# Moving norm work between passes, a later token refill and another landing place for one weight slab

### What does this kernel compute?

```python
x = x + 0.5 * ffn(layernorm(x))
x = x + attn(layernorm(x))          # 8 heads of 128, causal; rms norm with gamma inside
x = x + 0.5 * ffn(layernorm(x))

def ffn(x):                          # hidden 4096
    lt = x[:, 1:17]                  # 16 tokens make per-sequence weights
    even, odd = lt[:, ::2], lt[:, 1::2]
    m1 = (even[:, :4, :, None] * odd[:, :4, None, :]).reshape(B, H, D)
    m2 = (even[:, 4:, :, None] * odd[:, 4:, None, :]).reshape(B, D, H)
    h = gelu(x @ (W1 + scale * m1).T + b1)
    return h @ (W2 + scale * m2).T + b2
```

### What does the change do?

Four things change.

- For the turn to attention, the 16 squares stand in 12 first-layer slots in place of 16, GpSimd's 14 sums come one by one behind the residual adds of pass 0 and not in front of them, and the sums of squares, variances and roots move to later slots: the first half tile into pass 0's second layer, the second into pass 1's.
- For the turn to the next sequence, the second half tile's squares, sums and root move from the end of pass 0 into pass 1's second layer; the root inside pass 1's first layer is gone.
- The refill of the second tile's tokens at the start of the next sequence is asked for in pairs behind the steps of pass 0's second layer, and those who read the tokens wait for each chunk by itself.
- At the program's start, slab 1 lands in two unused stretches of the arena, not in the two f32 buffers, and slab 2 waits for slab 0's conversion.

```diff
         def f32_half(feed, half):
+            if feed == (0, "f1", 1):
+                return arena[:, 12288 + 4096 * half: 16384 + 4096 * half].bitcast(F32)
             return F_ahead if feed[1:] == ("f2", 1) and half == 0 else F[half]
...
             elif st == "f1":
-                for c in range(CC):
-                    e.wait_ge(g[f"xl{c}"].sem, g[f"xl{c}"].at((seq, n0 // NT)))
+                e.wait_ge(g[f"xl{cc}"].sem, g[f"xl{cc}"].at((seq, n0 // NT)))
...  TensorE, side()
-                if ti == 1 and p == 0 and a[0] == "at":
-                    for n, half in ((a, 0), (b, 1)):
-                        if slot == 34 + 7 * half:
-                            ln_squares_sum(*n, half)
-                            ln_mean(*n)
-                if ti == 1 and p == 0 and a[0] == "f1":
+                if ti == 1 and a[0] == "at":
+                    if (p, slot) == (0, 47):
+                        ln_squares_sum(*a, 0)
+                        ln_mean(*a)
+                    if (p, slot) == (1, 33):
+                        ln_squares_sum(*b, 1)
+                        ln_mean(*b)
+                if ti == 1 and a[0] == "f1":
                     if 36 <= slot < 44:
-                        ln_square(*a, slot - 36)
-                    if 50 <= slot < 58:
-                        ln_square(*b, slot - 50)
-                    if slot in (45, 53):
-                        ln_mean(*norms[slot == 53])
+                        ln_square(*norms[p], slot - 36)
+                    if slot == 45:
+                        ln_mean(*norms[p])
...  ScalarE
-                            if p == 1 and n == 0 and norms is not None and norms[0][0] == "f1":
-                                ln_rstd(*norms[1])
...
-                if ti == 1 and p == 0 and a[0] == "at":
-                    if slot < 8:
-                        square_ahead((st, seq), ti, *a, slot)
-                    elif slot < 16:
-                        square_ahead((st, seq), ti, *b, slot - 8, a)
-                    for n, half in ((a, 0), (b, 1)):
-                        if slot == 36 + 7 * half:
-                            ln_musq(*n)
-                        if slot == 41 + 7 * half:
-                            ln_rstd(*n)
-                if ti == 1 and p == 0 and a[0] == "f1":
+                if ti == 1 and p == 0 and a[0] == "at" and slot < 12:
+                    for i in range((4 * slot + 2) // 3, (4 * slot + 6) // 3):
+                        square_ahead((st, seq), ti, *norms[i // 8], i % 8, a if i >= 8 else None)
+                if ti == 1 and a[0] == "at":
+                    if slot == (48, 34)[p]:
+                        ln_musq(*norms[p])
+                    if slot == (53, 38)[p]:
+                        ln_rstd(*norms[p])
+                if ti == 1 and a[0] == "f1":
                     if 34 <= slot < 42:
-                        ln_square(*a, slot - 34)
-                    if 48 <= slot < 56:
-                        ln_square(*b, slot - 48)
+                        ln_square(*norms[p], slot - 34)
                     if slot == 46:
-                        ln_musq(*a)
-                    if slot == 52:
-                        ln_rstd(*a)
-                    if slot == 54:
-                        ln_musq(*b)
+                        ln_musq(*norms[p])
+                    if slot == 48:
+                        ln_rstd(*norms[p])
...  VectorE: the variances move with them
-                            elif a and a[0] == "f1":
-                                ln_var(*b)
...
-                            if norms and not new and p == 0 and norms[0][0] == "f1" and j == 2:
-                                ln_var(*norms[0])
+                            if norms and not new and (norms[0][0], j) in (("at", 2 - 2 * p), ("f1", 2)):
+                                ln_var(*norms[p])
...
-                            if norms and not new and p == 0 and norms[0][0] == "at" and j < 2:
-                                ln_var(*norms[j])
...  GpSimd
-                        if st == "f1" and seq > 0 and ti == 0 and p == 0:
-                            pool.wait_ge(g["wbt"].sem, g["wbt"].at(((seq, "f1", 2), 1)))
-                            for oc in range(CC):
-                                refill(seq - 1, 1, oc)
...
-                            for n in norms:
-                                for j in range(7):
-                                    ln_sum(*n, j)
+                            later = [(n, j) for n in norms for j in range(7)]
...
                             for pos in EVICTED[p]:
                                 residual_add(f, ti, p, j, pos)
+                                if later:
+                                    n, c = later.pop(0)
+                                    ln_sum(*n, c)
...
+                            if st == "f1" and seq > 0 and (ti, p) == (0, 0):
+                                refill(seq - 1, 1, 2 * j)
+                                refill(seq - 1, 1, 2 * j + 1)
...  the queue of weight loads
-                    elif k > 0:
-                        user = FEED[k - 2] if (st, idx, half) == ("f2", 2, 0) else FEED[k - 1]
+                    elif k > 1:
+                        user = FEED[k - 2] if (st, idx, half) == ("f2", 2, 0) or k == 2 else FEED[k - 1]
                         sp.wait_ge(g["wbt"].sem, g["wbt"].at((user, half)))
```

More of the change, by code:

```diff
@@ L74 @@
 )
-DMA_SIGS = ("ini", "late", "xs0", "xs1", "xs2", "fl0", "fl1", "fa", "wc0", "wc1", "wc2", "last") + tuple(
+DMA_SIGS = ("ini", "late", "xs0", "xs1", "xs2", "fl0", "fl1", "fa", "fb", "wc0", "wc1", "wc2", "last") + tuple(
     f"xl{i}" for i in range(8)) + tuple(f"st{i}" for i in range(8)) + tuple(
@@ L375, in f32_half @@
         def f32_half(feed, half):
+            if feed == (0, "f1", 1):
+                return arena[:, 12288 + 4096 * half: 16384 + 4096 * half].bitcast(F32)
             return F_ahead if feed[1:] == ("f2", 1) and half == 0 else F[half]
         def f32_landed(feed, half):
+            if feed == (0, "f1", 1):
+                return g[("fa", "fb")[half]]
             return g["fa" if feed[1:] == ("f2", 1) and half == 0 else f"fl{half}"]
@@ L1189, in ln_add @@
                 t = ln_places(st, n0)[0]
-                if j == 0 or st == "at":
-                    r_ready(dve, st, seq, n0, j + 1)
+                if j == 0:
+                    r_ready(dve, st, seq, n0, 0)
+                r_ready(dve, st, seq, n0, j + 1)
                 if j == 0:
@@ L1463, in ffn @@
                                 ln_one(*k, c)
-                            if norms and not new and p == 0 and norms[0][0] == "at" and j < 2:
-                                ln_var(*norms[j])
-                            if norms and not new and p == 0 and norms[0][0] == "f1":
-                                if j < 2:
-                                    ln_sum(*norms[j])
+                            if norms and not new and p == 0 and norms[0][0] == "f1" and j < 2:
+                                ln_sum(*norms[j])
                             if j == 3 and p == 0 and not new:
@@ L1723, in ffn @@
                             pool.wait_ge(g["xnd"].sem, g["xnd"].at((st, seq, NT + 512, CC - 1)))
-                            for n in norms:
-                                for j in range(7):
-                                    ln_sum(*n, j)
+                            later = [(n, j) for n in norms for j in range(7)]
+                        else:
+                            later = []
                         apply = [[], [], [], []]
```

### What did one profiled run look like?

One profiled execution on the slowest core, in us unless ns is written; L12 is line 12 of the kernel. 1 busy time (PEld: TensorE's weight loads), 2 busy tenths in 40 slices (PEclk: granted clock), 3 DMA queues, 4 the chain that ended last, 5 costly groups with the idle time before them and its releaser, 6 DMA issues.

```text
span 2693.4 us, 43606 instructions; the slowest of 8 cores (2680.9 to 2693.4 us)
## 1 busy us (share of the span) xinstructions
PE 2544.8 (94%) x12252; PEld 1122.8 (42%) x12252; DVE 1871.9 (69%) x2459; ACT 1273.3 (47%) x2111; POOL 750.5 (28%) x584
## 2 busy tenths in 40 slices
PE   4999999999998999999999999999999989999999
PEld 1444344444443344444444443444444433444444
DVE  5678848757667767767776778595666767677654
ACT  3334534457676233444532534435677752243443
POOL 1156832100000105633232666240000010156124
PEclk8999999999999999999999999999999999999999
DMA  5785222202101158572288951232111113685423
GB/s 173 234 273 201 77 84 90 48 17 32 17 1 48 63 188 269 185 219 79 94 247 255 264 157 63 79 79 40 24 17 17 21 44 95 194 274 159 155 79 125
DMA packets 58079, 321.82 MB, mean 119 GB/s; under 512 B 6528, under 2 KB 6656, under 8 KB 25088
## 3 DMA queue, kind: packets, MB, share of 16 engines
q1 hardware_dynamic: 43648, 281.29, 32.9%
q0 software_dynamic: 14208, 37.75, 6.7%
HBM read 251.92 MB, written 83.89 MB: 125 GB/s over the span
## 4 chain that ended last, share of the span: by engine, by line
PE 75%; DVE 11%; issue 6%; DMA 4%; POOL 3%; ACT 2%; DVEq 0%; SPq 0%; POOLq 0%; ACTq 0%
PE ps L691 23%; PE ps L663 15%; PE ps L637 10%; PE ps L769 7%; PE ps L812 4%; PE ps L765 4%; PE ps L826 4%; DMA xn<-wall 3%; PE ps L736 2%; DVE wb L1264 2%; POOL tC L1635 1%; PE ps L562 1%; PE ps L843 1%; DVE wb L1300 1%; DVE tA L1584 1%
## 5 line engine op out<-in xcount | busy, mean ns | idle before, releaser
L691 PE MATMUL ps<-arena,wb 128*128 128x512 bf16 x3584 | 792.7, 380 | 9.0 <-DVE R L1375 5.3
L663 PE MATMUL ps<-xn,wb 128*128 128x512 bf16 x2528 | 567.3, 384 | 18.3 <-DVE wb L1264 14.0
L691 PEld LDWEIGHTS ps<-arena,wb 128*128 128x128 bf16 x3584 | 350.2, 98 | 449.1 <-issue 39.1
L1264 DVE SCALAR_TENSOR_TENSOR wb<-ps,oddc,xn 128x512 bf16<-128x512 f32 x504 | 342.5, 743 | 171.7 <-PE ps L562 93.6
L1162 ACT ACTIVATE pb<-ps,negm 128x512 bf16<-128x512 f32 (+3 forms) x640 | 370.5, 625 | 124.7 <-PE ps L812 70.6
L1671 POOL TENSOR_TENSOR R<-R,pb 128x512 f32<-128x512 f32 x192 | 257.6, 1345 | 612.5 <-ACT pb L1062 551.9
L663 PEld LDWEIGHTS ps<-xn,wb 128*128 128x128 bf16 x2528 | 248.2, 99 | 333.3 <-issue 49.1
L1037 ACT ACTIVATE arena<-ps,small 128x512 bf16<-128x512 f32 x320 | 219.1, 689 | 323.8 <-PE ps L663 320.6
L1300 DVE TENSOR_TENSOR wb<-wb 128x1024 bf16<-128x1024 bf16 x352 | 277.1, 822 | 66.8 <-PE ps L691 47.9
L637 PE MATMUL ps<-xn,wb 128*128 128x512 bf16 x1344 | 298.5, 383 | 20.1 <-ACT arena L1004 6.5
L769 PE MATMUL ps<-xn,wb 128*128 128x512 bf16 x1024 | 251.3, 380 | 3.6 <-ACT arena L1128 1.4
(11 more groups left out here) (131 smaller groups left out, 2806.7 us busy)
## 6 DMA issues: line engine op xcount, KB each, us to landing
xn<-wall SPq DMA_DIRECT2D x126, 1024.0 KB, 8.4
kept<-wb SPq DMA_DIRECT2D x64, 1024.0 KB, 11.0
wb<-kept SPq DMA_DIRECT2D x64, 1024.0 KB, 5.8
wb<-wall POOLq DMA_DIRECT2D x16, 1024.0 KB, 10.8
outT<-R POOLq DMA_DIRECT2D x24, 512.0 KB, 11.1
R<-xT SPq DMA_DIRECT2D x16, 512.0 KB, 13.9
R<-xT POOLq DMA_DIRECT2D x16, 512.0 KB, 16.9
outT<-R SPq DMA_DIRECT2D x16, 256.0 KB, 7.0
```

Source lines behind the costliest of these rows:

```text
L663: m = pe.matmul(ps[i][:, :], wt[:, cc * 512 + i * 128: cc * 512 + (i + 1) * 128], xsl(st, cc, t0 + nh * 512), start=(cc == 0), stop=(cc == ...
L691: m = pe.matmul(ps[b][:, :], wt[:, x % 2 * 512 + x // 2 * 128: x % 2 * 512 + x // 2 * 128 + 128], act_block(blk, x), start=(pos in (0, 1, ...
L1264: i = dve.scalar_tensor_tensor(wt[:, c0:c0 + 512], ps[4][:, :], odd[:, n * 8 + cc: n * 8 + cc + 1], f32_half(feed, half)[:, k * 512:(k + 1 ...
```

### What were the times without the change?

| | before |
|---|---|
| time, median of 3 runs | 2699.83 us (2696.65 to 2865.71) |
| profiled execution, time | 2694.93 us |
| profiled execution, span of the slowest core | 2693.4 us |
| TensorE busy | 2544.8 us (94%) |
| VectorE / ScalarE / GpSimd busy | 1871.9 / 1273.3 / 750.5 us |
| chain of waits, by engine | PE 75%, DVE 11%, issue 6%, DMA 4%, POOL 3%, ACT 2% |
| GpSimd residual add (L1671, from pb), mean of 192 | 1345 ns |
| 56 second-layer matmuls, one step, in the chain | 12.09 us |

### What happened to the run time?

New time over old: 0.9962, so close to no change.

The changed kernel takes 2686.45 us (median of 9 runs) against 2699.83 us before: a ratio of 0.9962, with a 95% interval of 0.9952 to 0.9973. The forecast was 2685 us. In the profiled executions the slowest core gained 10.2 us (2693.4 to 2683.2) and the median of the eight cores 14.0 us.

What follows compares the result with a forecast made beforehand. TensorE is busy 2544.8 of 2693.4 us, so only about 150 us of waiting can be won. The terms 5 + 4 + 5 + 3 - 2 = 15 us come off 2699.8, giving 2685 us, between 2671 and 2697.

Steps and rivals of the forecast that it cites:

- Start: Program start, 30 to 60 us: slab 1 landing in the arena no longer waits for slab 0's buffers, later slabs start earlier; 5 us.
- Turns to attention: Two turns, 300 to 345 us at the first: GpSimd's 14 sums leave the stage, VectorE takes over as limit; 2 us each, 4 in all.
- GpSimd's square sums ending earlier: At the two turns to attention: a reason given, beside the 14 sums leaving, for the 4 us gain; no size of its own.
- Turn to the next sequence: Pass 1's first layer: the root stops the gelus, 4.7 us in one wait; moved behind evictions it should be hidden, 5 us.
- The 2 us back: Pass 1's third step: VectorE meets the second tile's root in order before the next slab's conversion; a loss of 2 us.
- Refill: 1400 to 1425 us, TensorE idle 5.9 us, transfers at 0.95: the token refill moves out of this; 3 us gain.
- its bytes only move: The token refill's bytes move into another busy stretch, so only 3 us were counted, against 6.1 us of waits for slabs.
- the case for a slower end: GpSimd falls behind TensorE's 12.09 us per step, holding evictions, and the late root delays the slab feed: 2710 us.

### Why was the prediction right, and why its terms were not?

**The main cause of the measured time.** The kernel became faster because GpSimd's 14 sums for attention's norm no longer run under the first-layer groups of seven products in pass 0. While they ran there, VectorE's adds of two bf16 tiles of 1024 columns took 1.75 us each in place of 0.69, and TensorE waited 3.4 us in that stage for a VectorE add behind them; the stage took 31.6 us and takes 26.3 now, at each of the two turns to attention. The same groups in `f2`, where GpSimd was idle, took 25.9 us already in the kernel before. With the sums alone put in front again the stage took 31.4 and 31.6 us and the kernel 2693.2 us, a ratio of 0.9992 to the kernel before, so no gain was left that is clear of noise. Fourteen adds for which nobody waits, put under another stage, stretched VectorE's adds there to 1.75 us as well and that stage by 1.5 us. The Trainium skill says in "SBUF — State Buffer", section "SBUF: two separate sides", that VectorE and GpSimd share a pair of ports which one instruction holds exclusively, VectorE when it has two SBUF inputs; by that rule adds with a PSUM operand go free, and the trace agrees: they took 0.69 us beside the 1.75 us.

**The sum was right, by terms that cancelled.** The forecast was 2685 us and 15 us of gain; 2686.45 us were measured, and by the ratio of 0.9962 a gain of about 10 us. So the gain was two thirds of the forecast, and that the time came within 1.5 us is partly luck: it was counted from 2699.8 us, 3 us above the 2696.9 us on which the ratio rests. In the median of the cores the pieces are 0 at the start, 11.1 for the turns to attention, 3.3 in attention, 4.8 for the turn to the next sequence and -5.8 in the tile behind it; the slowest core, which sets the time, gained less, 10.2 us in the profiled executions. Of the five terms two were wrong altogether.

- *Start, 5 us forecast, nothing measured.* The forecast was that slab 1, landing elsewhere, would be converted sooner. The step that failed was reading TensorE's wait of 7.1 us for conversions as a wait for the slab. The first tile took 239.4 us before and after, and the wait is 7.5 us now; with slab 1 put back the kernel lost nothing (2683.2 us). VectorE had the slab and waited for TensorE's row broadcast, which stands behind the first matmul group. The wait named who came last, and I didn't ask for whom that one was waiting.
- *Turns to attention, 4 us forecast, 11 us measured* (5.2 and 5.9), and about 3 us in attention. The mechanism was named (the sums leave the stage) but its size was read off VectorE's busy share, 24.58 of 25 us, as a limit that would remain. That busy time was itself made by GpSimd: after the move VectorE is busy 22.69 us of 25 and waits for TensorE, and where GpSimd is idle, in `f2`, it is busy 16.20 us of 25.3 in the same groups. With this turn alone changed (and slab 1's place, which moved nothing) the kernel took 2677.6 and 2677.9 us, 17.5 us under the kernel before, timed beside it. The turns (11.1) and attention (3.8) account for 14.9 of them in the median of the cores; the rest isn't settled.
- *GpSimd's square sums ending earlier.* Counted among the reasons for the turns to attention and worth nothing: TensorE's wait behind them was 1.7 us and is 1.6 us.
- *Turn to the next sequence, 5 us less 2 us forecast, 4.8 us measured in the turn.* The root that stopped the gelus is gone from pass 1's first layer, which lost 6.6 us of its 56.2; pass 0's second layer lost 1.7 us. The 2 us back, for VectorE that stands for the late root in order, were the right mechanism, but too small: pass 1's second layer alone takes 3.3 us longer. The line of the kernel after (start us, us, idle before):

```profile
1348.34 0.69 DVE L1221 TENSOR_TENSOR tB<-R,ps 128x512 f32<-128x512 f32 x1 [6.57 <-ACT tC L934]
```

  The delay then goes on into the slab feed: with the refill early, the next first layer takes 67.1 us with the late root and 63.2 us without, 3.9 us more. With the early refill the kernel takes 2677.8 us without this part and 2676.2 us with it; with the late refill 2682.8 and 2686.3 us. None of these differences is clear of noise, so no gain of this part in the time is shown.
- *Refill, 3 us gain forecast, a loss measured.* The refill of tokens was to leave the beginning of the tile, where TensorE waited 6.1 us (a wait of its row broadcast for VectorE's conversions, not for the slabs themselves). That part came: the first layer there takes 61.0 us with the late refill and 67.1 us with the early one. The step that failed was "its bytes only move": I counted on slack in the busy stretch they move into. The feed of slabs had none: VectorE's waits for slabs around the beginning of pass 1 came to 27.0 us, and 5.3 us with the refill back at the start of pass 0; pass 1's first layer took 66.7 and 60.4 us. The median core loses 2.4 us in the tile (230.0 to 232.4). On the slowest core it is dearer: the kernel with the refill alone put back took 2676.2 us, 10 us less than the change as it was made and 7 us less than the change without slab 1's new place, timed beside it.

Of the case for a slower end, one half (GpSimd with its 14 more sums falling behind in pass 0's second layer) did not come: that layer became 1.8 us shorter at each turn, 51.7 to 49.9 us, although GpSimd does its 14 sums under it. The other half, the late root delaying the slab feed, did, with the 3.9 us above.

### What carries over to other kernels?

When an engine looks saturated in a stage, compare the mean time of one of its instructions there with the same shape elsewhere: a stretched instruction can point to another engine's work, and moving that work can free a stage that a busy share says is full. Before counting a wait as won, follow it one step further, to what the one waited for was itself waiting for. And a transfer moved out of a stall into a stretch that runs without one is safe only if the feed there has slack; look at the wait for the feed, since the share of the transfers hardly differed here (0.78 with the late refill, 0.75 with the early one), and at the slowest core as well as the median.

### What I had not expected of the hardware

- VectorE's 1024-column bf16 add of two SBUF tiles took 1.75 us under GpSimd's adds, 2.5 times its 0.69 us. GpSimd paid as well: its f32 add of 512 columns took 1.53 to 1.57 us in the mean under VectorE's adds, and 1.27 us where VectorE worked on PSUM operands. The trace shows the two taking turns, one instruction of each in about 1.67 us, a little less than the 1.96 us that 0.69 and 1.27 add up to. That fits the lock of which the Trainium skill tells in "SBUF — State Buffer", section "SBUF: two separate sides".
- Moving the second root to pass 1's second layer spared attention a wait of TensorE's of 1.3 us at its beginning: ScalarE loaded a table at 507.6 us before and none there after, since the set was already in from 446.9 us. The number of table loads, 30, did not change.
- The late refill spread the cores: the same tile took 223.8 to 237.3 us on the eight cores with the late refill, 223.3 to 229.1 us in the kernel before, and 228.3 to 231.4 us with the refill alone put back.
